# The first two batches' output projection started inside a recurrence, with one transfer a tile

**Profile.** How to read it: one execution, slowest core, us unless ns; L and a number is a source line. 1 busy time by engine, 2 the same in 40 slices (tenths; PEclk the granted TensorE clock), 3 DMA queues, 4 the chain that set the end, 5 groups by cost and what they waited for, 6 DMA issues and landing times. The chain is left out here.

```text
span 1937.1 us, 52760 instructions
## 1 busy us (share of the span) xinstructions
PE 1860.9 (96%) x22570; PEld 1431.5 (74%) x22570; DVE 1367.3 (71%) x1381; ACT 892.6 (46%) x1158; POOL 1236.3 (64%) x970
## 2 busy tenths in 40 slices
PE   6989999999999999999999888999999999999998
PEld 5867777777777777777777556767777775678886
DVE  4126777777777777777777882849999997558675
ACT  4123444444444444444443564467777775533340
POOL 4117777777777777777775992139999996435220
PEclk9999999999999999999999999999999999999999
DMA  5545555565555554655555422044245231112201
GB/s 199 161 152 162 164 181 165 157 191 168 176 170 178 168 180 150 195 164 177 167 166 161 156 75 68 0 102 144 64 95 173 63 79 64 44 45 91 73 11 44
DMA packets 194937, 249.16 MB, mean 129 GB/s; under 512 B 30416, under 2 KB 120976, under 8 KB 187408
## 3 DMA queue, kind: packets, MB, share of 16 engines
q1 hardware_dynamic: 194704, 245.78, 40.6%
HBM read 163.75 MB, written 81.99 MB: 127 GB/s over the span
## 5 line engine op out<-in xcount | busy, mean ns | idle before, releaser
L611 ACT ACTIVATE a_pt<-a_shift 128x2048 f32<-128x2048 f32 x128 | 245.2, 1915 | 469.5 <-PE a_o L920 455.2
L529 POOL TENSOR_TENSOR a_half<-a_pt 128x1024 f32<-128x1024 f32 x128 | 307.2, 2400 | 232.2 <-ACT a_pt L611 224.6
L723 DVE TENSOR_TENSOR a_shift<-a_s,a_neg_rows 128x2048 f32<-128x2048 f32 x113 | 259.0, 2292 | 92.6 <-ACT a_neg_rows L622 92.6
L1227 POOL TENSOR_TENSOR m_state<-m_state,m_c_row 128x512 f32<-128x512 f32 x240 | 299.9, 1288 | 30.3 <-DVE m_state L1429 30.2
L710 DVE TENSOR_REDUCE a_top<-a_s 128x128 f32<-128x2048 f32 x113 | 259.0, 2292 | 40.0 <-PE a_s L877 40.0
L1429 DVE TENSOR_TENSOR_SCAN m_state<-m_decay,l_banks 128x512 f32<-128x512 f32 x240 | 274.6, 1202 | 16.8 <-ACT m_decay L1322 11.6
L1549 PEld LDWEIGHTS l_banks<-m_diag,m_du_t 128*32 128x32 f32 x8192 | 223.9, 110 | 79.3 <-DVE m_state L1429 36.4
L1549 PE MATMUL l_banks<-m_diag,m_du_t 128*32 128x128 f32 x8192 | 249.2, 275 | 18.5 <-DVE m_state L1429 9.5
L836 PE MATMUL a_pj<-l_x_hi,l_w_hi 128*128 128x512 f32 x448 | 208.5, 465 | 0.0
L520 POOL TENSOR_TENSOR l_x_lo<-a_raw,l_x_hi 128x512 fp32r<-128x512 f32 x120 | 155.1, 1293 | 81.1 <-ACT l_x_hi L598 81.1
L837 PE MATMUL a_pj<-l_x_hi,l_w_lo 128*128 128x512 f32 x448 | 177.6, 396 | 0.0
(11 more groups left out here) (275 smaller groups left out, 3615.1 us busy)
## 6 DMA issues: line engine op xcount, KB each, us to landing
kv_scratch<-a_k_new SPq DMA_DIRECT2D x128, 256.0 KB, 2.5
kv_scratch<-a_v_new SPq DMA_DIRECT2D x128, 256.0 KB, 3.1
a_stack<-kv_scratch SPq DMA_DIRECT2D x512, 64.0 KB, 2.3
a_v<-kv_scratch SPq DMA_DIRECT2D x32, 1024.0 KB, 5.5
a_raw<-in_ctx SPq DMA_DIRECT2D x120, 256.0 KB, 3.1
a_q_stack<-q_scratch SPq DMA_DIRECT2D x128, 64.0 KB, 2.1
m_spread_odd<-d_scratch SPq DMA_DIRECT2D x32, 256.0 KB, 4.7
e_ew_raw<-in_ew SPq DMA_DIRECT2D x8, 1024.0 KB, 4.8
```

Of the source, the lines that this page charges most:

```text
L529: nc.gpsimd.tensor_tensor(half[:], w[:, 0:2], w[:, 2:4], ALU.add).then_inc(halved, 1)
L611: nc.scalar.activation(pt_head(g, p), shift[:].rearrange("p (i n) -> p i n", n=BANK), ACT.Exp).then_inc(exped, 1)
L723: dve.tensor_tensor(shift[:].rearrange("p (k q) -> p k q", q=L), s_ps[:].rearrange("p i n -> p (i n)").rearrange("p (k q) -> p k q", q=L), ...
L1227: nc.gpsimd.tensor_tensor(s, s, c_row[t // DT][:, k], ALU.mult).then_inc(pool_weighed, 1)
```

**Starting point.**

- time, median of 3 runs: 1936.14 us (1935.56 to 1936.95)
- the profiled execution's own time: 1938.87 us
- its span: 1937.1 us
- TensorE busy: 1860.9 us, 96%
- VectorE busy: 1367.3 us, 71%
- GpSimd busy: 1236.3 us, 64%
- ScalarE busy: 892.6 us, 46%
- recurrence, about: 1290 to 1629 us
- expert stage, about: 1630 us to the end

**Task.**

```python
# mixer: DIN = 1024 channels, N = 16 states
delta = softplus(dt @ w_dt)
deltaA = exp(delta[..., None] * A)
deltaBu = delta[..., None] * B[:, :, None, :] * u[..., None]
# h = deltaA * h + deltaBu, along the 128 positions
y = einsum('bldn,bln->bld', hs, C) + u * D
x = x + (y * silu(res)) @ w_out          # the output projection, 1024 -> 512
# experts: starts with layernorm(x)
```

**Patch.** Output projection: batch 0's chunks 0 to 5 are issued one in each of tiles 10 to 15, into a bank of their own (6); its chunk 6 near the end of the last tile; then chunks 0 to 6 of batch 1, four ahead of the last summing and three behind it, into bank 0. The next stage adds chunk 7 of both. Batch 2 is now done there in full float32 too (8 matmuls for 24), so that splitting of u begins with batch 3. To free bank 6, delta's matmul of tile t + 2 goes into the bank of the turned du (7) from tile 2 on. Transfers: the four 1 MB stores of the diagonals go one in a tile and not two, the output weights come in two halves of 1 MB in two tiles and not in one of 2 MB, the small writes of diagonals go eight in each of tiles 6 and 7 and not four in each of 4 to 7, and each of these waits for the twelfth drive of the tile before.

```diff
@@ -1082,7 +1082,7 @@
         add_up = at_place("add_up", [P, P // Q], wo_at + 6 * 1024)
         b_turned = at_place("b_turned", [P, BG, N], wo_at + 7 * 1024)
         op, ip, tp = banks[:, 0:2, :], banks[:, 2:6, :], banks[:, 7, :]
-        y_ps, drive, d_ps, turn_ps = banks[:, 0:2, :], banks[:, 2:2 + DRIVES, :], banks[:, 6, :], banks[:, 7, :]
+        y_ps, drive, turn_ps = banks[:, 0:2, :], banks[:, 2:2 + DRIVES, :], banks[:, 7, :]
         (w_in_s, i_made, i_out, taps, conv_done, u_done, padded, xd_made, xd_out, a_in) = st.sems(
             "w_in", "i_made", "i_out", "taps", "conv_done", "u_done", "padded", "xd_made", "xd_out", "a_in")
         wi_in = st.sems("wi_in0", "wi_in1")
@@ -1112,7 +1112,8 @@
         finish_no, close_no = (lambda t: 2 * t + 1), (lambda t: 2 * t + 2)
         MID = TILES // G
         STORED, SET = Q, Q + N
-        made_delta = lambda t: drive[:, LEAD, :] if t == 1 else d_ps
+        made_delta = lambda t: (banks[:, 6, :], drive[:, LEAD, :], turn_ps)[min(t, 2)]
+        HELD = TILES - (AHEAD - 1)
         LEAD = 3
 
         @block.sync
@@ -1185,22 +1186,26 @@
             store_bc(1)
             for t in range(1, TILES):
                 spread_delta(t)
-                if t == 1:
+                if t != MID:
+                    sp.wait_ge(driven, UNITS * (t - 1) + 12)
+                if 2 <= t < 2 + Q:
+                    store_diagonals(t - 2)
+                if t == MID - 2:
                     load_row(1)
+                if t in (MID - 2, MID - 1):
+                    half = N // 2 * (t - MID + 2)
+                    for n in range(half, half + N // 2):
+                        set_diagonals(n)
                 if t == MID + 1:
                     sp.wait_ge(pool_weighed, MID * (UNITS - 1))
                     sp.wait_ge(dve_weighed, MID)
-                    sp.dma_start(rows[:], w_out).then_inc(w_out_in, 16)
-                if t in (2, 3):
-                    store_diagonals(2 * t - 4)
-                    store_diagonals(2 * t - 3)
-                if 4 <= t < MID:
-                    for n in range(4 * t - 16, 4 * t - 12):
-                        set_diagonals(n)
+                if MID < t <= MID + 2:
+                    cs = slice(KC * (t - MID - 1), KC * (t - MID))
+                    sp.dma_start(rows[:, cs], w_out[:, cs]).then_inc(w_out_in, 16)
                 if t == MID:
                     for k in range(Q):
                         load_diagonals(k)
-            sp.wait_ge(w_out_in, 16)
+            sp.wait_ge(w_out_in, 32)
 
         @block.gpsimd
         def _(pool):
@@ -1510,7 +1515,7 @@
                 if t == DT:
                     pe.wait_ge(xd_out, 2)
                 if t >= 2:
-                    pe.wait_ge(delta_out, t)
+                    pe.wait_ge(du_t_out, t)
                 pe.matmul(made_delta(t), wd[0:DTR, d * P:(d + 1) * P], xd[0:DTR, cols_of(t)], start=True, stop=True)\
                   .then_inc(d_made, 1)
 
@@ -1592,27 +1597,30 @@
                 project(LAST_GATES + 6 + n)
             pe.wait_ge(i_out, LAST_GATES + 7)
             make_drive(*steps[2])
-            def project_first(chunks):
+            def project_ahead(b, chunks):
                 for c in chunks:
-                    pe.matmul(y_ps[:, 0, :], u[:, c, 0:L], rows[:, c, :], start=(c == 0), stop=False)
+                    pe.matmul(banks[:, 0 if b else 6, :], u[:, c, b * L:(b + 1) * L], rows[:, c, :], start=(c == 0), stop=False)
 
             for t, k, j, q in steps:
                 r = q % UNITS
+                if r == 10 and t >= HELD:
+                    if t == HELD:
+                        pe.wait_ge(w_out_in, 32)
+                    project_ahead(0, [t - HELD])
                 if q + LEAD < len(steps):
                     make_drive(*steps[q + LEAD])
                 if q == len(steps) - LEAD:
-                    pe.wait_ge(w_out_in, 16)
+                    project_ahead(0, [AHEAD - 1])
                     pe.wait_ge(skipped, close_no(TILES - 2))
-                    project_first(range(0, 1))
                 if q >= 6 and (q - 6) % Q == 0:
                     add_units((q - 6) // Q)
                 if r == 13 and t + 2 < TILES:
                     make_delta(t + 2)
                 if r == 9 and t + 1 < TILES:
                     turn_du(t + 1)
-            project_first(range(1, 5))
+            project_ahead(1, range(4))
             add_units(Q * TILES - 1)
-            project_first(range(5, AHEAD))
+            project_ahead(1, range(4, AHEAD))
 
 
 E = 8
@@ -1698,6 +1706,8 @@
         added_no, stats_no, mean_no, var_no, root_no, scaled_no = (lambda b, i=i: 6 * b + i + 1 for i in range(6))
         rooted_no, normed_no = (lambda b: 2 * b + 1), (lambda b: 2 * b + 2)
 
+        projected = lambda b: (banks[:, 6, :], banks[:, 0, :])[b] if b < 2 else ps[:, b % 4, :]
+
         expert_no = lambda i: B + NT + G + i + 1
         output_no = lambda n: expert_no(UNITS + n)
 
@@ -1756,11 +1766,11 @@
 
             def rest_of_output(b):
 
-                pool.wait_ge(u_hi_out, b - 1)
+                pool.wait_ge(u_hi_out, b - 2)
                 nc.gpsimd.tensor_tensor(u_lo[:, b % 2], u[:, :, batch(b)], u_hi[:, b % 2].bitcast(F32),
                                         ALU.subtract).then_inc(u_lo_out, 1)
 
-            for b in range(2, B):
+            for b in range(3, B):
                 rest_of_output(b)
                 if b in (3, 4):
                     rest_of_expert(0, b - 3)
@@ -1784,7 +1794,7 @@
         @block.scalar
         def _(act):
             def round_output(b):
-                if b >= 4:
+                if b >= 5:
                     act.wait_ge(made, b - 1)
                 nc.scalar.copy(u_hi[:, b % 2], u[:, :, batch(b)]).then_inc(u_hi_out, 1)
 
@@ -1829,9 +1839,9 @@
             for c in range(DT):
                 nc.scalar.copy(wo_hi[:, c], rows[:, c]).then_inc(w_hi_out, 1)
                 if c in (3, 5):
-                    round_output(2 + c // 5)
+                    round_output(3 + c // 5)
             for b in range(B):
-                if 2 <= b and b + 2 < B:
+                if 3 <= b and b + 2 < B:
                     round_output(b + 2)
                 normalise(b)
                 if b >= 1:
@@ -1903,7 +1913,7 @@
 
             def statistics(b):
                 dve.wait_ge(made, b + 1)
-                dve.tensor_tensor(xres[:, b, :], xres[:, b, :], ps[:, b % 4, :], ALU.add).then_inc(chain, 1)
+                dve.tensor_tensor(xres[:, b, :], xres[:, b, :], projected(b), ALU.add).then_inc(chain, 1)
                 dve.wait_ge(chain, added_no(b))
                 dve.bn_stats(stats[:, b, :], xres[:, b, :]).then_inc(chain, 1)
                 dve.wait_ge(chain, stats_no(b))
@@ -2075,17 +2085,17 @@
                 pe.matmul(out, w_hi, x_lo, start=False, stop=False)
                 return pe.matmul(out, w_lo, x_hi, start=False, stop=final)
 
-            WHOLE = 2
+            WHOLE = 3
             for b in range(B):
                 if b >= 4:
-                    pe.wait_ge(chain, added_no(b - 4))
+                    pe.wait_ge(chain, added_no(max(b - 4, 1)))
                 if b == WHOLE:
                     pe.wait_ge(wo_lo_out, DT)
                 if b >= WHOLE:
-                    pe.wait_ge(u_lo_out, b - 1)
-                for c in range(0 if b else AHEAD, DT):
+                    pe.wait_ge(u_lo_out, b - 2)
+                for c in range(0 if b >= 2 else AHEAD, DT):
                     if b < WHOLE:
-                        mm = pe.matmul(ps[:, b, :], u[:, c, batch(b)], rows[:, c, :], start=(c == 0), stop=(c == DT - 1))
+                        mm = pe.matmul(projected(b), u[:, c, batch(b)], rows[:, c, :], start=(c == 0), stop=(c == DT - 1))
                     else:
                         mm = three(ps[:, b % 4, :], u_hi[:, b % 2, c], u_lo[:, b % 2, c], wo_hi[:, c], wo_lo[:, c], c == 0,
                                    c == DT - 1)
```

**Effect.** Change in run time: +0.31%.

The changed kernel took 1941.37 us, median of 8 executions (1940.05 to 1943.24), where the kernel before took 1936.05 (1933.61 to 1936.95): ratio 1.0031, 95% interval 1.0022 to 1.0041, that is 4 to 8 us slower. The profiled execution took 1941.77 us, its span is 1940.0 us. TensorE is busy for 1861.8 us (1860.9 before), nearly the same.

What follows compares the result with a forecast made beforehand. VectorE was taken to pace the recurrence, with TensorE nearly full, and TensorE the expert stage from the first normalised batch. Terms 0.7 - 1.6 + 0.9 + 1.4 gave plus 1.4 us: 1937.5 us, range 1933.0 to 1941.0.

Steps and rivals of the forecast that it cites:

- One product a tile, charged 0.7 us in all: Recurrence, six tiles: TensorE falls behind about 0.25 us a tile, 1.5 in all; drives made ahead hide some; plus 0.7 us.
- Two long transfers' waits, minus 1.6 us: Recurrence: VectorE's losses of 1.17 us (two stores) and 0.76 us (output weights) mostly go with one late transfer a tile.
- The turned du in delta's bank, nothing: Recurrence: sharing the bank costs nothing, as the next tile's drives wait for the same copy anyway.
- A third product behind the last summing, plus 0.9 us: End of the recurrence: three products instead of two stand behind the last summing, plus 0.9 us.
- The expert stage, plus 1.4 us: Expert stage start: TensorE idles some 7 us, batch 2 takes 7.1 us plus 2.0 for lost clock; plus 1.4 us.
- The strongest way to the other side: Expert stage: splitting and statistics come earlier, TensorE goes straight to batch 2, no clock lost, 6.2 us less 1.5 saved: 1930 us.

**Why the prediction was wrong in size.**

**The main cause.** The change puts products where TensorE's time sets the pace, one in each of six tiles of the recurrence and one more in the tail before the barrier to the expert stage, and gets nothing for them: the seven products of the second batch that it takes out of the start of the expert stage had only filled TensorE's wait for a normalised batch there. By the traces the six cost 2.7 us, the tail 0.9, and the expert stage lost 1.4 on top, by the rows through batch 2 in full float32. The first term is shown best: four of these tiles took 21.08 us and not 20.46, and with the six products left out they took 20.45 again and the kernel 2.5 us less (ratio 1.0018 and not 1.0031; by the medians 0.8 us, so that the traces carry this more than the times). With the second batch's products all back in the expert stage the kernel took 3.1 us less (1.0015; by the medians 2.2), but 1.8 us of clock that it gained on batch 2 are in that, of which the kernel before had lost 1.6 as well. The whole loss is 5.3 us by the medians and 6.0 by the ratio.

**One product a tile, charged 0.7 us in all.** This step failed: by the traces it is 2.7 us, as the end of the recurrence went from 2.12 us ahead to 0.58 behind, 2.5 of it in four tiles and 0.2 at the last summing. The prediction took TensorE's wait of 0.63 us a tile as room that any product could use, so that only 0.25 us a tile were left, and looked to the three drives made ahead as the buffer. Neither held: a product cost 0.62 us in each of the first four tiles, from the first on. A scan may start only when the summing has freed its place in a ring of nine states, and in each tile one scan already started 0.18 us behind that summing, with next to nothing to spare. The trace of the kernel before had shown it: where TensorE paused for 1.05 and 0.65 us ahead of this summing, VectorE waited 1.17 and 0.76 us behind it. TensorE's waits stand elsewhere in the tile. With the product put three units later, closer ahead of the summing, the tile grew to 21.46 us although TensorE still waited 0.80 us in it. In the last two tiles a product cost no more than that 0.2 us; there delta's matmul, which in the others stands ahead of the summing, is no longer made.

**Two long transfers' waits, minus 1.6 us.** This step failed too. The new order of the transfers alone, on the kernel before, made a ratio of 1.0001 (0.9992 to 1.0011). The two waits did go, but a wait of 0.85 us came in another tile, and at the start of tile 8 VectorE waited 2.56 us and not 1.19, behind a pause of TensorE of 2.41 us. Nor were the two waits a fixed price of the old order: in the changed kernel with the old order there was 0.79 us in one place and none beside the output weights. They were the pauses of TensorE just named, ended by the same summing. Why TensorE pauses longer at tile 8 with the new order, no run here shows.

**The turned du in delta's bank, nothing.** Right: without the six products, but with the shared bank, tiles took 20.45 us.

**A third product behind the last summing, plus 0.9 us.** Right: the tail before the barrier grew by 0.86 us.

**The expert stage, plus 1.4 us.** Right as measured, though the terms that the prediction gives for it, 7.1 + 2.0 us for batch 2 against 7.4, come to 1.7 and not 1.4. The turning stood 9.39 us behind the stage's start (9.40 before), TensorE waited 7.44 us, and the stage lost 1.39 us up to the end of batch 2. The granted clock was 0.54 in the 3.9 us behind the wait, and batch 2 took 8.80 us; at full clock, in the kernel with the second batch's products back, it took 7.03. But the kernel before had lost as much clock, 0.57 in 3.9 us, behind a wait of 1.44 us. By the rows the 1.4 us come from batch 2's form, 8 matmuls in full float32 (6.87 us at full clock up to the turning) for 24 of split operands (5.55 us), and not from the longer wait; no run changes the form alone.

The Trainium skill, TensorE: Matmul & The Clock Gate, section "What's actually happening", knows two levels of this clock, 1.2 and 2.4 GHz. By that the trace agrees: the weight loads of batch 2 start 0.85 us apart in the slow stretch (1642.47, 1643.32, 1644.17) and 0.43 apart behind it (1645.53, 1645.96).

With the two terms set right the sum is 2.7 + 0.1 + 0.9 + 1.4 = 5.1 us, where 5.3 were measured. The direction was right; the range of 1933.0 to 1941.0 ended 0.4 us too low.

**The strongest way to the other side** was that the first batch's statistics would come early enough for TensorE to go straight on to batch 2, so that the 6.2 us of its work taken out of the stage were saved. They did not: TensorE waited 7.44 us. With the turning put behind batches 2 and 3, TensorE ran on and batch 3 was 8.3 us earlier, but only 2.7 us of that lasted, as GpSimd's part of batch 4 came too late, and the kernel took 1.7 us less. In the order as it is, no part of the 6.2 us could be had.

**What to carry to other kernels.**

An engine's wait is room only for work that is issued in it or between it and the next hand-over that someone waits for; before work is put into a full loop, find the closest hand-over behind it (here the freeing of a ring's place) and how late it already comes. A rare wait in the trace of before can show that place: look for what the other engine did just ahead of it, also where the profile names a third one. Work that fills another wait costs nothing where it is: taken away, it leaves a longer wait. And a wait beside a transfer is not yet the price of that transfer: see whether it comes in every profile of the same program.

**What the runs showed of the hardware beyond what was expected.**

TensorE waited for nothing that the profile names while large transfers ran: 2.47 us beside 4 MB read back in the changed kernel (0.88 before), 0.65 beside the 2 MB of output weights in the kernel before and nothing there in another kernel with the same transfers, 3.16 and 1.82 ahead of tile 1 in the kernels before and after. The profile lists a queue of instructions (179 packets, 2.93 MB, 0.6% of the 16 DMA engines' time) beside that of the data, so late instructions would explain it; no run here isolates that. The Trainium skill, Runtime: NRT & Kernel Launch, section "Instruction fetch mechanics", holds such fetches to be mostly hidden.

Eight writes of 512 single elements each held the engine that issues transfers for 12.6 us; the next delta's spreading went out later for it, and here nothing waited for that.

The time a slower clock costs depends on what it falls on: in the kernel with the second batch back the clock was at 0.50 from 1629 to 1633 us, on products that had time, and that cost nothing that showed; in the changed kernel it fell on batch 2, for which the engines behind it waited, and cost 8.80 - 7.03 = 1.8 us.
